# Gate/up tiles and down products spread over all sixteen states of a unit

**Trace summary.** How to read it: one execution, slowest core, us unless ns; L and a number is a source line. 1 busy time by engine, 2 the same in 40 slices (tenths; PEclk the granted TensorE clock), 3 DMA queues, 4 the chain that set the end, 5 groups by cost and what they waited for, 6 DMA issues and landing times.

```text
span 1007.5 us, 12420 instructions
## 1 busy us (share of the span) xinstructions
PE 738.9 (73%) x3968; PEld 567.7 (56%) x3968; DVE 760.5 (75%) x1051; ACT 442.1 (44%) x1004; POOL 665.3 (66%) x294
## 2 busy tenths in 40 slices
PE   2301302797589887798689888888589888999998
PEld 2201101786259844786259844776259845974983
DVE  2489979878978796878977697879977699882220
ACT  2575743554345632554345633553346534431110
POOL 0649899666966698466866698476876699790000
PEclk9555555998899998989899889998899898999999
DMA  6583362346115621357115631366115532650520
GB/s 247 179 302 105 125 251 84 124 159 236 48 32 178 227 102 49 106 178 242 42 37 179 217 107 51 107 205 213 42 53 179 210 94 76 217 190 13 179 82 21
DMA packets 51731, 138.13 MB, mean 137 GB/s; under 512 B 6080, under 2 KB 6464, under 8 KB 51664
## 3 DMA queue, kind: packets, MB, share of 16 engines
q1 hardware_dynamic: 33808, 72.28, 21.5%
q10 hardware_dynamic: 17856, 65.02, 18.6%
HBM read 124.43 MB, written 12.85 MB: 136 GB/s over the span
## 4 chain that ended last, share of the span: by engine, by line
DVE 32%; PE 28%; issue 18%; ACT 9%; POOL 9%; DMA 2%; ACTq 1%; SPq 1%; DVEq 1%; POOLq 0%
PE ps L461 14%; PE ps L435 10%; DVE st L881 8%; DVE st L876 5%; DVE st L862 5%; POOL st L748 5%; POOL acc L758 3%; PE ps L377 3%; DVE gu L934 2%; ACT ps_da L605 1%; DVE gu L928 1%; DVE ps L823 1%; ACTq L625 1%; ACT gu L630 1%; DVE gate L889 1%
## 5 line engine op out<-in xcount | busy, mean ns | idle before, releaser
L748 POOL TENSOR_TENSOR st<-st,crow 128x1024 f32<-128x1024 f32 x128 | 319.2, 2494 | 206.6 <-ACT carry L612 105.1
L461 PE MATMUL ps<-xhigh,whigh 128*128 128x256 f32 x1024 | 304.8, 298 | 64.5 <-DVE gu L934 29.0
L758 POOL TENSOR_TENSOR acc<-acc,st 128x1024 f32<-128x1024 f32 x128 | 319.0, 2492 | 9.7
L605 ACT ACTIVATE ps_da<-delta,decay 128x255 f32<-128x255 f32 (+1 forms) x512 | 221.5, 468 | 218.7 <-DVE st L881 130.3
L461 PE MATMUL ps<-xlow,whigh 128*128 128x256 f32 x1024 | 299.9, 293 | 0.0
L461 PE MATMUL ps<-xhigh,wlow 128*128 128x256 f32 x1024 | 299.8, 293 | 0.0
L461 PEld LDWEIGHTS ps<-xhigh,whigh 128*128 128x128 f32 x1024 | 205.5, 201 | 76.2 <-issue 34.6
L435 PE MATMUL ps<-wd,gu 128*128 128x512 f32 x512 | 234.1, 614 | 5.3 <-DVE gu L934 5.3
L461 PEld LDWEIGHTS ps<-xlow,whigh 128*128 128x128 f32 x1024 | 205.5, 201 | 0.0
L461 PEld LDWEIGHTS ps<-xhigh,wlow 128*128 128x128 f32 x1024 | 204.6, 200 | 0.0
L881 DVE TENSOR_TENSOR_SCAN st<-ps_da,carry,st 128x256 f32<-128x256 f32 x256 | 174.5, 732 | 6.5 <-ACT ps_da L605 3.4
(11 more groups left out here) (70 smaller groups left out, 502.7 us busy)
## 6 DMA issues: line engine op xcount, KB each, us to landing
wlow<-low_parts ACTq DMA_DIRECT2D x124, 512.0 KB, 3.9
brow<-bc_rows SPq DMA_DIRECT2D x64, 256.0 KB, 3.5
crow<-bc_rows SPq DMA_DIRECT2D x64, 256.0 KB, 3.4
gu<-in_w_gu SPq DMA_DIRECT2D x10, 512.0 KB, 5.7
low_parts<-gu SPq DMA_DIRECT2D x10, 512.0 KB, 4.5
xch<-in_x SPq DMA_DIRECT2D x4, 1024.0 KB, 7.6
wd<-in_w_down SPq DMA_DIRECT2D x8, 512.0 KB, 5.4
x<-in_x SPq DMA_DIRECT2D x8, 512.0 KB, 4.9
```

The source lines that it names most:

```text
L461: mm = nc.tensor.matmul(bank[:, i * L:(i + 1) * L], weights, data[:, k, :], start=(k == 0 and m == 0), stop=(k == DT - 1 and m == 2))
L605: a = nc.scalar.activation(ps_da[i][:, e, 1 - h:], delta[h][:, et, 1 - h:], ACT.Exp, scale=decay[:, et, n:n + 1])
L748: nc.gpsimd.tensor_tensor(s[:], s[:], crow[n // 2 % 2][:, n % 2:n % 2 + 1, :].broadcast_to([P, ET, L]), ALU.mult).then_inc(scaled, 1)
L758: nc.gpsimd.tensor_tensor(acc[h][:], acc[h][:], st[n % SBUFS][:], ALU.add).then_inc(added, 1)
```

**Old kernel.**

| | before |
| --- | --- |
| time, median of three runs | 1006.84 us |
| the profiled execution | 1009.28 us |
| its span | 1007.5 us |
| TensorE matmul busy | 738.9 us (73%) |
| VectorE busy | 760.5 us (75%) |
| GpSimd busy | 665.3 us (66%) |
| ScalarE busy | 442.1 us (44%) |
| mean granted TensorE clock | 0.869 |

**Computes.**

```python
# context: (4, 512, 256), x: (4, 512, 512); all float32
def ssm(hidden, z):                              # hidden = context, z = layernorm(x)
    xc = causal_depthwise_conv4(in_proj_w @ hidden) + conv_b     # 512 channels
    u = silu(xc)
    dt_lo, Bm, Cm = split(x_proj_w @ u)          # 16 + 16 + 16 rows
    delta = softplus(dt_proj_w @ dt_lo + dt_b)
    # for each of 16 states n, over the time t:
    #   state = state * exp(delta * A[n]) + delta * u * Bm[n];  y += state * Cm[n]
    return (y + D * u) * silu(z)

x = x + ssm(ctx, layernorm(x))
h = layernorm(x)
x = x + (silu(h @ w_gate.T) * (h @ w_up.T)) @ w_down.T           # 2048 hidden channels
```

**Patch.** The tiles of a unit are made in the slots 8 to 21 (a slot of 16 or more lies in the next pass, 16 lower) and taken by ScalarE and VectorE one slot after they are made. The down products of the first 128 tokens stand in slots 14 to 22, those of the second in 24 to 28, one product at a time between the tiles. The four PSUM banks are given out anew: two for tiles (three before), one for down products (two before, shared), one for all transposes and projections (shared with tiles and downs before). The transposes, the projections, the norm and the two finishing sums move to other states. The number of tile matmuls, down products, scans and their sizes stay.

```diff
-TILE_SLOT = tuple(7 + k * 9 // HT for k in range(HT))
-TILE_BANK = (0, 1, 2)
-DOWN_BANK = (1, 3)
-TURN_BANK = (2, 0)
-ROWS_BANK = 3
+TILE_SLOT = (8, 9, 10, 11, 12, 13, 13, 14, 15, 15, 16, 17, 18, 19, 20, 21)
+DOWN_SLOT = ((14, 15, 15, 16, 16, 17, 17, 18, 18, 19, 19, 20, 20, 21, 22, 22),
+             (24, 24, 24, 25, 25, 25, 26, 26, 26, 27, 27, 27, 28, 28, 28, 28))
+TILE_BANK = (0, 1)
+DOWN_BANK = 2
+TURN_BANK = 3
...
+        def due(slots, u, n, inside):
+            now = [(u - 1, k) for k, s in enumerate(slots) if s == n and (inside or 0 <= u - 1 < UNITS)]
+            return now + [(u - 2, k) for k, s in enumerate(slots) if s == n + NST and (inside or 0 <= u - 2 < UNITS)]
...
+            def project_in(u, i, turns):
                 pe.wait_ge(ctx_loaded, 16 * (u + 1))
...
+                if turns and i == 0:
+                    pe.wait_ge(x2_ready, 2 * (u - 1))
+                elif turns:
+                    pe.wait_ge(xlow_ready, 2 * (u - 1))
...
+            def transpose_y(v, t):
+                if t == 0:
+                    pe.wait_ge(yg_ready, v + 1)
+                    pe.wait_ge(dt_read, min(2 * (v + 2), 2 * UNITS) if isinstance(v, int) else 2 * (v + 2))
+                else:
+                    pe.wait_ge(x2_ready, 2 * v + 1)
...
+            def transpose_norm(v, t, prepares):
+                pe.wait_ge(xh_ready, 2 * v + t + 1)
+                if t == 1:
+                    pe.wait_ge(xlow_ready, 2 * v + 1)
...
+            def feed(v, tile):
+                if tile == 0:
                     pe.wait_ge(xlow_ready, 2 * (v + 1))
-                elif tile > 2:
-                    pe.wait_ge(gu_ready, HT * v + tile - 2)
+                wait(pe, gu_ready, HT * v + tile - 1)
...
-                if downs:
-                    down(u - 2, 0, range(HT))
-                if turns:
-                    transpose_y(u - 1)
-                if downs:
-                    down(u - 2, 1, range(4))
-                if prepares:
-                    project_in(u + 1, 0)
...
-                for tile in range(HT):
-                    if turns:
-                        feed(u - 1, tile, prepares)
-                    if prepares and tile == 3:
-                        project_x(u + 1)
-                    if prepares and tile in (5, 7):
-                        project_dt(u + 1, (tile - 5) // 2)
+                for n in range(NST):
+                    if turns and n in (1, 2):
+                        transpose_y(u - 1, n - 1)
+                    if prepares and n in (3, 7):
+                        project_in(u + 1, (n - 3) // 4, turns)
+                    if turns and n in (5, 6):
+                        transpose_norm(u - 1, n - 5, prepares)
+                    if prepares and n == 9:
+                        project_x(u + 1)
+                    if prepares and n in (10, 11):
+                        project_dt(u + 1, n - 10)
+                    for v, tile in due(TILE_SLOT, u, n, inside):
+                        feed(v, tile)
+                    for t in range(TT):
+                        for w, tile in due(DOWN_SLOT[t], u, n, inside):
+                            down(w, t, tile)
...
             # ScalarE, per state n
-                    if turns and n == 3:
+                    for v, tile in due(tuple(s + 1 for s in TILE_SLOT), u, n, inside):
+                        tanh_gate(v, tile, inside or v < UNITS - 1 or tile < HT - LOWS)
+                    if prepares and n in (3, 7):
+                        take_in(u + 1, 1 - h, (n - 3) // 4)
+                    if turns and n == 4:
                         norm_y(u - 1, 1 - h)
-                    if turns and n == 5:
-                        take_norm(u - 1)
-                    if prepares and n in (4, 6):
-                        take_in(u + 1, 1 - h, (n - 4) // 2)
+                    if turns and n in (5, 6):
+                        take_norm(u - 1, n - 5)
...
             # VectorE, per state n
-                    here = [tile for tile in range(HT) if turns and TILE_SLOT[tile] == n]
+                    here = due(tuple(s + 1 for s in TILE_SLOT), u, n, inside)
...
-                    if turns and n == 2:
-                        add_y(u - 1, 1 - h, b if h else b - 1)
+                    if turns and n in (2, 3):
+                        add_y(u - 1, 1 - h, b if h else b - 1, n - 2)
...
+                    if prepares and n in (4, 8):
+                        convolve(u + 1, (n - 4) // 4)
...
+                    if turns and n in (6, 7):
+                        take_low(u - 1, n - 6)
+                    if downs and n == 7:
+                        finish(u - 2, h, 0)
...
+                    if downs and n == 13:
                         finish(u - 2, h, 1)
```

**After the run.** The edit cost 11.2% of the run time.

The kernel after takes 1120.2 us (median of four runs, 1118.13 to 1120.62) against 1007.5 us before (four runs taken with it): a ratio of 1.112 (95% interval 1.110 to 1.115), 113 us slower.

A forecast was written before the change was run, and what follows sets the result against it. It took VectorE as fullest, about 92 us of work per 112.5 us unit, the rest waits. Net gain near 4.5 us (12.7 - 8) in seven units, 32 us, and 3 us lost: 1007 - 32 + 3, about 978 us, 8 in 10 between 930 and 1018.

The forecast's parts named there:

- 12.7 us won per pass at the tanh: VectorE's wait for the tanh of a fresh tile: taking tiles one state later should remove most of 12.7 us per unit.
- 8 us lost per pass to new stalls behind hand-overs: Tiles queued behind transposes or projections on TensorE: some 2 us of stall in about four states, 8 us a unit.
- 3 us lost at the end: After the last scan: two more tiles (5.8 us), less down products already made (2.6 us), so 3 us lost.
- The 121 us that the prediction started from: The stretch at the end, after the last scan, of which the prediction said 3 us are lost.
- The prediction's other way out: TensorE, broken into short stretches, gets its lower clock; 84 us become over 115, time 1030 us; chance of slower 0.25.

**Why the prediction was wrong.**

The main cause of the loss: in seven states of a pass the change puts the gate/up tile behind a hand-over in TensorE's in-order program (a transpose or projection that waits for another engine to give it its input or its PSUM bank). In four of them that hand-over can't start before VectorE has ended the same state; VectorE needs the tile in its next state, so the two engines take turns instead of working side by side. VectorE stood 20.9 us per full pass at the tiles of these four states, 0.8 us before the change. With only the order turned round, the tile ahead of the hand-over and all else as changed, these stalls fell to 5.7 us and the kernel from 1120.2 to 1029.7 us, 80% of the loss.

The prediction's sum was 12.7 us won per pass at the tanh, 8 us lost per pass to new stalls behind hand-overs, in seven passes, and 3 us lost at the end, so 978 us. All three terms failed, and the first two by enough that either alone turns a gain into a loss.

- **New stalls of 8 us per pass: right in kind, wrong in size.** The prediction had about four states with 2 us each, as a tile of 2.9 us less 1.2 us of VectorE work. Measured were 5.2, 4.5, 4.2 and 7.0 us. The formula left out what stands on the path beside the tile: the hand-over (0.8 to 1.1 us for transposes, 3.1 to 3.7 us for projections in the chain of the pass that starts at 632 us), the tanh behind the tile (tile end 649.85, next scan 651.07: 1.2 us), and the clock. In the pass that starts at 501 us TensorE idled 3.64 us before the first transposes; its granted clock was then 0.50, the lower level of 1.2 GHz, from 514.1 to 518.5 us, and 1.00 behind that. Its matmuls came every 0.21 us instead of 0.12, so most of the tile ran slowly and its 24 matmuls took 4.9 us, not 2.9. The Trainium skill, in the page "TensorE: Matmul & The Clock Gate", section "Part 1: The HAM clock gate", gives an idle TensorE 1.2 GHz and a busy one 2.4 GHz; the granted clock of 0.50 and 1.00 here agrees with it.
- **That 12.7 us per pass at the tanh would mostly vanish: this step failed outright.** Outside the four states VectorE still waited 13.8 us per pass for the tanh (11.9 us before), and with the order put right 13.6 us (19.2 us in all less 5.7). Taking a tile one state later helps where the tile is late by less than that state. In state 13 the tile is ready early and ScalarE is not: in the pass that starts at 501 us ScalarE is busy without a break from the softplus, its two table loads (1.28 us each) among it, until the tanh at 611.98 us, 3.4 us after TensorE had made the tile (its last matmul ends at 608.62 us). The old kernel had such a stall in state 12 (4.9 us per pass). L577 and L579 are the softplus, L605 the decays of the scan, L630 the tanh:

```profile
605.53 1.06 ACT L577 ACTIVATE tmp<-tmp 128x1024 f32<-128x1024 f32 x1
606.61 1.28 ACT L579 ACT_TABLE_LOAD   x1
607.91 1.06 ACT L579 ACTIVATE tmp<-tmp 128x1024 f32<-128x1024 f32 x1
608.99 1.28 ACT L605 ACT_TABLE_LOAD   x1
...
611.98 0.36 ACT L630 ACTIVATE gu<-ps 128x256 f32<-128x256 f32 x1
```

- **That the end would lose 3 us: too little.** The prediction had two more tiles behind the last scan (5.8 us), less 2.6 us of down products already made. The trace has 549 tile matmuls there instead of 384, seven more tiles of 24, and 63 down products instead of 59: six of the sixteen tile slots lie in the next pass, and the down products behind them. So the stretch takes 130.8 us instead of 104.3, with TensorE busy for 122.3 instead of 98.5 us. (The 121 us that the prediction started from begin 16.3 us before the last scan ends.) This is TensorE's own time: with the tiles put ahead it still takes 128.6 us, and with the second half's down products cut to a quarter of their columns 110.6 us. The pass before it lost 10.3 us (97.8 instead of 87.6 us); with the order put right it takes 88.4 us.
- **What the sum did not have.** VectorE's wait for the transposed norm, 4.3 us per full pass before, is gone, and a new one came: in states 7 and 8 VectorE's scans wait for the decays from ScalarE, which stands idle until TensorE has made the second norm transposes and the second projection (5.0 us per pass, 0.7 us before). A full pass grew by 16.8 us in all. The sum also counted seven passes; only five do everything, since the second has no down products yet and the last no projections.
- **What is left when the order is put right:** 19.6 us of the span, 24.3 us behind the last scan, 0.8 us in the last pass and 5.8 us in the six passes ahead of it, less 11.3 us won at the start.
- **The prediction's other way out, TensorE at its lower clock with 84 us of work per pass grown to more than 115 us: not the cause.** In the five full passes TensorE was busy 95.4 us each, 92.4 us before; the mean granted clock fell from 0.91 to 0.88. It did lengthen the stalls: in the chain of the pass that starts at 632 us the four tiles behind hand-overs took 4.01, 4.27, 3.40 and 3.75 us instead of 2.87, some 4 us of the 20.9. But with the second half's down products narrowed the clock was lower still (0.81 over the kernel, 0.84 after) while the time was 23 us shorter, and with the order put right it came back to 0.90 in the full passes. So it is read as following the waits.
- **Two banks for tiles instead of three: small.** TensorE waited 27.0 us in all for the product that frees a bank, 29.0 us before. Its one regular place gives VectorE a stall in state 15 (2.7 us per pass), behind the state that takes two tiles.
- **One bank for transposes and projections: its share is open.** It makes each hand-over wait for the one before, which is why the hand-overs of two of the four states wait for VectorE's sum of the state (L895, the transposed rows added to the residual). The wait for the decays in states 7 and 8 also comes through it, as the code and the chain are read; it stayed at 4.8 us with the order put right. What the single bank costs was not isolated: no kernel with another bank was tried.

**What to carry to other kernels.**

On engines that run in order, the place of a wait can count more than its length (here 90 us by order alone, and nothing for 53 us of wait taken from GpSimd): put the work that is ready ahead of the hand-over that is not, above all where another engine needs that work one step later. A slack of one step is lost when the producer can start only at the end of the consumer's step; to cost a stall, add everything from the end of that step to the use (hand-over, tile, tanh, clock), not the largest piece alone. The Trainium skill says in the page "PSUM — Partial Sum Buffer", section "Engine vs sequencer instructions", that ScalarE, VectorE and GpSimd take their queues strictly in order and that matmuls start and complete in program order; the reorder that gave 90 us at equal work agrees with it.

A shift to a later pass also leaves more work behind the last scan, where nothing hides it: here that stretch grew by 26.5 us.

**What the runs showed that was not expected.**

The start became 11.8 us shorter (pass 1 begins at 134.3 instead of 146.1 us). In the traces the second of the first two projections no longer waits for the first one's convolution, and ScalarE takes it 10.3 us earlier. The lines are of the kernel before and of the kernel after (start us, us, instruction, idle time before it):

```profile
22.18 0.60 ACT L517 ACTIVATE xin<-ps 128x512 f32<-128x512 f32 x1 [10.18 <-PE ps L377]
```

```profile
11.89 0.60 ACT L517 ACTIVATE xin<-ps 128x512 f32<-128x512 f32 x1
```

This was read from the traces alone and not isolated.

Moving GpSimd's two small instructions for the norm's reciprocal deviation one state later, all else as changed, took 53 us of wait from an engine with 59% busy time and changed nothing (1119.6 us): GpSimd waited elsewhere instead.
